# Local attention layers in 32-query blocks over 64 keys, with the row maximum subtracted by TensorE

## The chip, the cores and the metric

The program runs on all 8 cores of one Trainium2 chip. Two cores share each of the four batches: one takes the first 640 tokens, the other the last 640, of which it delivers 384. No core talks to another. The metric is the device time of the slowest core, in microseconds (us).

## The reference, cut to what matters

Two transformer-like blocks are computed over 4 x 1024 tokens of 128 features. Only the last part is touched here: six local layers, each an attention and a feed-forward part with a residual around both. Of the attention of one layer this matters:

```python
q = l2norm(q) * qs;  k = l2norm(k) * ksc          # 16 heads of 64
q = q * cos * scale + rotate_half(q) * sin * scale
k = k * cos * inv + rotate_half(k) * sin * inv    # inv = 1 / scale
# windows of 32 queries; keys: the window before and its own (64)
mask = (it < jb) | (it > jb + 32) | (jb == -1)
sim = where(mask, -max, einsum(q, k) * 8.0)
out = einsum(softmax(sim), v)
```

The feed-forward part is a layer norm, two projections of 341 features, a GELU gate and a projection back to 128.

## The kernel before, in words

The function `windowed_layers` (L264) does all six layers. A core holds 5 tiles of 128 tokens; with 6 layers that makes 30 tiles in sequence. A tile has four items, each of 4 heads, so there are 120 items. Every engine runs one in-order program of rounds (`for i in rounds`). In round i it does a different step of several items: the projections of item i, and steps of items i-2 to i-6, by the constants ROT, SCORE, SCALED, TURN_P and WEIGH; the steps of the tile (Y, SHIFT, NORMED, GATE, GELU, UP, Y2) come every fourth round. Which step stands ahead of which within a round is written out by hand, separately for each engine. Semaphores carry counts of items between the engines.

The path of an item before the change:

- PE projects q and k of four heads (`project`, L396, one 128x512 result in bank psQK) and v (L402) for two halves of 96 keys, since a block is 64 queries over 96 keys (KW = 96).
- ACT squares q and k (L540) and copies v out (L546). DVE multiplies q and k by the rotary tables (`rotate`, L625 and L629, six operations) and sums the squares (L634).
- POOL (`scale_qk`) clamps the sums (L745), adds the rotary products (L749, L751), raises 8 numbers per row to the power -0.5 (L756) and scales k (L759). q stays unscaled: its norm comes in later, as the scale of the exponential.
- PE transposes (L412), ACT copies out (L553, L554), PE adds a mask by a matmul (L422) and multiplies (`score`, L428: 8 matmuls of 64 queries by 96 keys, on four quarters of the array).
- DVE takes maxima and scales them (L639, L643). ACT takes four exponentials, one for each head, each with a read of the accumulated sum (L562). DVE inverts the sums (L647), POOL scales (L739), PE transposes (L439), DVE copies out (L661), PE multiplies by v (L453: 8 matmuls), DVE copies out (L654).
- Every fourth round has one step of a tile on PE: `y2` (L505) and `turn_normed` (L480); `gate` (L485); `y` (L464); `up` (L485) and `shift_tokens` (L473). In the round of `turn_normed`, DVE adds y2 (L701) and takes moments, POOL gives the deviation (L772, L774), DVE normalizes (L683). `hidden` (L694) stands ahead of `shift_tokens`.

I call the four rounds of a tile by these steps: the NORMED round (with y2), the GATE round, the Y round (with GELU on ACT) and the UP round (with SHIFT). psQK, psV, psT and psS are single buffers: `project` of item i waits for `rotate` of item i-1, and `score` for the exponentials of the item before.

## Time and profile before

| what | us |
|---|---|
| median of 3 runs (1679.2 to 1691.88) | 1682.3 |
| the profiled execution | 1684.43 |
| its span, slowest core (6) | 1682.6 |
| its local layers, first projection to the end | 883.7 to 1682.6 |

All rows below are of core 6 of the profiled execution. A row of a timeline gives start, busy time, engine, line, tiles (out<-in), shapes and count; in square brackets stands the idle time before it, and what ended it. The start of a row to the start of the next one on the same engine is what the first one occupies: operations overlap a little, and the busy time is longer than that.

### The profile page before, as it was taken

How to read it: one execution, taken by the hardware profiler on the slowest of the kernel's cores; microseconds unless marked ns; L12 is line 12 of the kernel's file. 1: busy time of each engine (PE TensorE's matmuls, PEld its weight loads, DVE VectorE, ACT ScalarE, POOL GpSimd, SP SyncE). 2: the span in 40 equal slices, each digit the busy share in tenths (PEclk: the TensorE clock that was granted, in tenths of full speed). 3: DMA queues.
4: the chain of work that ended last, by engine and by line, in shares of the span. 5: the costliest groups of instructions: out<-in, count | busy, mean ns of one | idle time of the engine just before them, and what ended most of it. 6: DMA issues, size and time to landing. Idle time of an engine off the chain costs nothing. (4 is left out here: it accounts for less than half of the span.)

```text
span 1682.6 us, 35971 instructions; the slowest of 8 cores (1658.8 to 1682.6 us)
## 1 busy us (share of the span) xinstructions
PE 1335.5 (79%) x13281; PEld 899.1 (53%) x13281; DVE 1147.8 (68%) x2962; ACT 840.5 (50%) x2178; POOL 720.8 (43%) x963
## 2 busy tenths in 40 slices
PE   4369996568996813999948889889889889889886
PEld 3124443445664601566634666666666666666665
DVE  3458888577772472788816777777777777777773
ACT  1112121116664101677715667767767767667662
POOL 1213232011110120000018887778777877787771
PEclk9655555679997765799968999999999999999996
DMA  6130000000000004322131000100100100100000
...
DMA packets 31005, 53.05 MB, mean 32 GB/s; under 512 B 8482, under 2 KB 23086, under 8 KB 29760
## 3 DMA queue, kind: packets, MB, share of 16 engines
...
## 5 line engine op out<-in xcount | busy, mean ns | idle before, releaser
L562 ACT ACTIVATE w_pr<-w_psS,w_nmax,w_rn 128x96 f32<-128x96 f32 x480 | 200.7, 427 | 183.2 <-DVE w_nmax L643 182.8
L756 POOL TENSOR_TENSOR w_rn<-w_ssm,w_half 128x8 f32<-128x8 f32 x120 | 207.8, 1731 | 0.0
L396 PE MATMUL w_psQK<-w_wqkv,w_xsT 128*128 128x512 f32 x240 | 135.8, 649 | 15.1 <-DMA w_scales<-scales_dram 11.3
L625 DVE TENSOR_TENSOR w_tc<-w_psQK,w_rot 128x256 f32<-128x256 f32 x240 | 100.6, 419 | 55.1 <-ACT w_sq L540 55.1
L402 PE MATMUL w_psV<-w_wqkv,w_xsT 128*96 128x256 f32 x480 | 137.0, 412 | 0.0
L1329 ACT ACTIVATE a_prT<-a_psE 128x512 f32<-128x512 f32 (+1 forms) x192 | 100.9, 578 | 61.0 <-PE a_psE L1172 59.7
L402 PEld LDWEIGHTS w_psV<-w_wqkv,w_xsT 128*96 128x96 f32 x480 | 85.3, 178 | 82.6 <-issue 67.0
L629 DVE TENSOR_TENSOR w_tsn<-w_psQK,w_rot 128x128 f32<-128x128 f32 x480 | 114.8, 281 | 0.0
L739 POOL TENSOR_TENSOR w_pr<-w_pr,w_rz 128x384 f32<-128x384 f32 x120 | 99.3, 827 | 18.0 <-DVE w_rz L647 18.0
L1600 DVE CUSTOM_DVE_ANT_0 c_z<-c_ps,c_bt 128x1024 f32<-128x1024 f32 x80 | 97.1, 1215 | 13.8 <-DMA c_bt<-bias 13.6
L731 POOL MEMSET w_kT<- 128x5376 f32 x1 | 4.6, 4578 | 235.4 <-POOLq L73 235.4
L1574 ACT ACTIVATE c_pr<-c_z,c_nmax 128x1024 f32<-128x1024 f32 x80 | 91.3, 1141 | 25.4 <-DVE c_nmax L1600 25.3
L453 PE MATMUL w_psO<-w_prT,w_v 96*64 96x64 f32 x1920 | 82.7, 228 | 18.6 <-DVE XNW L701 17.9
L562 ACT ACTIVATION_READ_ACCUMULATOR w_pr<-w_psS,w_nmax,w_rn 128x1 f32 x480 | 95.2, 198 | 0.0
L1517 PE MATMUL c_ps<-ident,c_pr 128*128 128x128 f32 x640 | 92.7, 291 | 0.0
L1517 PEld LDWEIGHTS c_ps<-ident,c_pr 128*128 128x128 f32 x640 | 72.9, 147 | 36.1 <-issue 32.8
L540 ACT ACTIVATE w_sq<-w_psQK 128x512 f32<-128x512 f32 x120 | 71.9, 599 | 38.1 <-PE w_psQK L396 37.8
L453 PEld LDWEIGHTS w_psO<-w_prT,w_v 96*64 96x64 f32 x1920 | 66.9, 138 | 41.8 <-issue 41.0
L647 DVE RECIPROCAL w_rz<-w_zs 128x4 f32<-128x4 f32 x120 | 21.0, 175 | 98.7 <-ACT w_pr L562 98.7
L751 POOL TENSOR_TENSOR w_kadd<-w_tc,w_tsn 128x256 f32<-128x256 f32 x120 | 87.1, 726 | 0.0
L749 POOL TENSOR_TENSOR w_qk<-w_tc,w_tsn 128x256 f32<-128x256 f32 x120 | 87.1, 726 | 0.0
L759 POOL TENSOR_TENSOR w_qk<-w_kadd,w_rn 128x256 f32<-128x256 f32 x120 | 73.7, 614 | 17.2
...
## 6 DMA issues: line engine op xcount, KB each, us to landing
...
qst<-a_rows SPq DMA_DIRECT2D x128, 2.2 KB
...
```

What stands on the lines that cost most here:

```text
L396: pe.matmul(psQK[:], xsT[:, WIN + t * P:WIN + (t + 1) * P], wqkv[:, b, u, 0:2 * GW], start=True, stop=True)\
L402: mm = pe.matmul(psV[0:KW, p * GW:(p + 1) * GW], xsT[:, at:at + KW], wqkv[:, b, u, 2 * GW:3 * GW], start=True, stop=True, skip_group_check ...
L453: mm = pe.matmul(psO[h % 2 * WD:(h % 2 + 1) * WD, h // 2 * P + p * HALF:h // 2 * P + (p + 1) * HALF], v[:, n % VR, p, h * WD:(h + 1) * WD] ...
L562: e = act.activation(pr[:, n % PRR, h, :], psS[:, h % 2, h // 2 * KW:(h // 2 + 1) * KW], ACT.Exp, bias=nmax[:, n % 2, h:h + 1], scale=rn[: ...
L625: dve.tensor_tensor(tc[:, n % 2, j], qkv[:, j], rot[:, b, t:t + 1, j, 0, :].broadcast_to([P, GH, WD]), ALU.mult)
L629: r = dve.tensor_tensor(tsn[:, n % 2, j, :, a], qkv[:, j, :, z], rot[:, b, t:t + 1, j, 1, a].broadcast_to([P, GH, 32]), ALU.mult)
L739: pool.tensor_tensor(part_, part_, rz[:, n % PRR].rearrange("p (h a) -> p h a", a=1).broadcast_to([P, GH, KW]), ALU.mult).then_inc(s["scal ...
L756: pool.tensor_tensor(rn[:, n % RNR], ssm[:, n % 2], half[:], ALU.pow).then_inc(s["rinv"], 1)
L1329: act.activation(prT[:, j % 2, u, 0:width], psE[n % BANKS][:, 0:width], ACT.Exp).then_inc(s["probs"], 1)
L1517: mm = pe.transpose(psT[k][:, j * P:(j + 1) * P], pr[:, n % RING, c:c + P], ident[:])
L1574: act.activation(pr[:, i % RING], z[:, i % 2], ACT.Exp, bias=nmax[:, i % 2:i % 2 + 1], scale=-1.0)\
L1600: dve.tensor_tensor_reduce(z[:, i % 2], psS(i), bt[:, h % 2, c:c + N], -1.0, 3.0e38, ALU.add, ALU.min, nmax[:, i % 2:i % 2 + 1]).then_inc( ...
```

## The change

Blocks become 32 queries over 64 keys (KW = 64). Four blocks of queries fill the 128 rows of a bank, so that psS holds [2 (head of a pair), 2 (near or far pair), 64] per row. `score` has 16 matmuls of 32 queries by 64 keys on eighths of the array. q is now scaled by its norm too. DVE takes the maxima of all four heads (negated), PE subtracts them by two matmuls with the identity as weights (`subtract_maxima`), and ACT takes one exponential of 128x256. DVE sums it (`sums`). The transposes of the probabilities are two and not four, into free columns of psS. `weigh` has 16 matmuls over 64 keys.

For the norms, ACT makes a guess by Ln and Exp for two items at a time (`guess_norms`, even rounds), and POOL does a Newton step in four small operations (`refine_norms`). `clamp` runs for two items in odd rounds. The rotary products are three DVE operations instead of six, and one POOL addition of 128x512 (`add_turned`) instead of two. The tables of ScalarE are loaded by hand: before the GELU and right behind it. The pipeline gets one round longer (Y2 is 17 behind and not 16), and the order within a round changes on every engine.

```diff
-KW = HALF + WIN
+KW = 2 * WIN
...
-    ROT, SCORE, SCALED, TURN_P, WEIGH = 2, 3, 4, 5, 6
-    FEATURES, Y, SHIFT, NORMED, GATE, GELU, UP, Y2 = -3, 10, 11, 12, 13, 14, 15, 16
-
-    VR, PRR, RNR = 9, 4, 6
+    ROT, SCORE, SCALED, TURN_P, WEIGH = 3, 4, 5, 6, 7
+    FEATURES, Y, SHIFT, NORMED, GATE, GELU, UP, Y2 = -2, 11, 12, 13, 14, 15, 16, 17
...
-        kT = m.sb("kT", [P, NG, 2, WIN + WT * P])
+        qkT = m.sb("qkT", [P, NG, 4, WIN + WT * P])
...
+        turned = m.sb("turned", [P, 3, 2 * GH * WD])
...
-        psQK, psV, psT, psP, psO, psF = (m.ps("ps" + n, [P, 512]) for n in "QK V T P O F".split())
-        psS = m.ps("psS", [P, 2, 512])
+        psQK, psV, psT, psF = (m.ps("ps" + n, [P, 512]) for n in "QK V T F".split())
+        psS, psO = m.ps("psS", [P, 2, 512]), m.ps("psO", [P, 2, 512])
...
+            def values(n):
...
+                for back in range(2):
+                    at = t * P + (1 - back) * WIN
+                    mm = pe.matmul(psV[:, back * GW:(back + 1) * GW], xsT[:, at:at + P], wqkv[:, b, u, 2 * GW:3 * GW],
...
+                if n >= 2:
+                    pe.wait_ge(s["prT_sb"], n - 1)
...
-                    pe.matmul(psS[:, c, 0:2 * KW], identb[:], masks[:, int(t > 0)], start=True, stop=False,
-                              skip_group_check=True)
-
-                for a, p, c in np.ndindex(2, 2, 2):
-                    r = slice(c * WD, (c + 1) * WD)
-                    at = t * P + p * HALF
-                    mm = pe.matmul(psS[p * HALF:(p + 1) * HALF, c, a * KW:(a + 1) * KW],
-                                   qT[r, n % 2, a, p * HALF:(p + 1) * HALF], kT[r, u, a, at:at + KW],
+                    pe.matmul(psS[:, c, 0:P], identb[:], masks[:, int(t > 0)], start=True, stop=False, skip_group_check=True)
+
+                for far, a, odd, c in np.ndindex(2, 2, 2, 2):
+                    r, g, at = slice(c * WD, (c + 1) * WD), 2 * a + odd, t * P + (2 * far + odd) * WIN
+                    mm = pe.matmul(psS[g * WIN:(g + 1) * WIN, c, far * KW:(far + 1) * KW],
+                                   qkT[r, u, a, WIN + at:2 * WIN + at], qkT[r, u, 2 + a, at:at + KW],
                                    start=False, stop=True, skip_group_check=True)
                 mm.then_inc(s["scores"], 1)
 
+            def subtract_maxima(n):
+                pe.wait_ge(s["maxes"], n + 1)
+                for c in range(2):
+                    mm = pe.matmul(psS[:, c, 0:P].rearrange("p (f k) -> p f k", f=2), ident[:],
+                                   nmax[:, n % 2, c].rearrange("p (f a) -> p f a", a=1).broadcast_to([P, 2, KW]),
+                                   start=False, stop=True, skip_group_check=True)
+                mm.then_inc(s["shifted_s"], 1)
...
+                pe.wait_ge(s["probs"], min(n + 2, items))
+                for c in range(2):
+                    mm = pe.transpose(psS[:, c, PT], pr[:, n % 2, c], ident[:])
                 mm.then_inc(s["prT_ps"], 1)
...
+                for a, odd, far, c in np.ndindex(2, 2, 2, 2):
+                    h, keys, q = 2 * a + c, slice(far * KW, (far + 1) * KW), (2 * a + odd) * WIN
+                    mm = pe.matmul(psO[c * WD:(c + 1) * WD, far, q:q + WIN], v[keys, n % VR, 1 - odd, h * WD:(h + 1) * WD],
+                                   prT[keys, n % 2, c, q:q + WIN], start=True, stop=True, skip_group_check=True)
                 mm.then_inc(s["pv"], 1)
...
+                if is_item(i - TURN_P):
+                    turn_p(i - TURN_P)
...
-                if is_item(i - TURN_P):
-                    turn_p(i - TURN_P)
                 if is_item(i - WEIGH):
                     weigh(i - WEIGH)
+                if is_item(i):
+                    values(i)
+                if is_item(i - SCORE):
+                    subtract_maxima(i - SCORE)
...
+            def guess_norms(k):
...
+                act.activation(logs[:, k % 2], ssm[:, k % 2], ACT.Ln).then_inc(s["logs"], 1)
+                act.wait_ge(s["logs"], k + 1)
+                act.activation(guess[:, k % 2], logs[:, k % 2], ACT.Exp, scale=-0.5).then_inc(s["guess"], 1)
...
+                act.activation(qkT[:, u, :, WIN + t * P:WIN + (t + 1) * P], psT[:].rearrange("p (a c) -> p a c", a=4),
+                               ACT.Copy).then_inc(s["qkT_sb"], 1)
...
+            def exponentials(n):
+                act.wait_ge(s["shifted_s"], n + 1)
...
-                act.wait_ge(s["nmaxes"], n + 1)
...
-                for h in range(GH):
-                    e = act.activation(pr[:, n % PRR, h, :], psS[:, h % 2, h // 2 * KW:(h // 2 + 1) * KW], ACT.Exp,
-                                       bias=nmax[:, n % 2, h:h + 1], scale=rn[:, n % RNR, h:h + 1], accum_out=zs[:, n % PRR, h:h + 1])
-                e.then_inc(s["probs"], 1)
+                    act.wait_ge(s["prT_ps"], n - 1)
+                act.activation(pr[:, n % 2], psS[:, :, 0:P], ACT.Exp).then_inc(s["probs"], 1)
...
+                act.preload_act_table_set("gelu_and_others")
...
+                act.preload_act_table_set("natural_log_exp_and_others")
 
             for i in rounds:
+                if is_item(i - SCALED):
+                    exponentials(i - SCALED)
+                if is_pair(i - 2):
+                    guess_norms((i - 2) // 2)
...
-                if is_item(i):
-                    evacuate_v(i)
...
-                if is_item(i - SCORE):
-                    exponentials(i - SCORE)
+                if is_item(i):
+                    evacuate_v(i)
...
-                for j in range(2):
-                    dve.tensor_tensor(tc[:, n % 2, j], qkv[:, j],
-                                      rot[:, b, t:t + 1, j, 0, :].broadcast_to([P, GH, WD]), ALU.mult)
...
-                        r = dve.tensor_tensor(tsn[:, n % 2, j, :, a], qkv[:, j, :, z],
-                                              rot[:, b, t:t + 1, j, 1, a].broadcast_to([P, GH, 32]), ALU.mult)
+                table = rot[:, b, t].rearrange("p (j a) k d -> p j a k d", a=1)
+                dve.tensor_tensor(tc[:, n % 2], qkv, table[:, :, :, 0, :].broadcast_to([P, 2, GH, WD]), ALU.mult)
...
+                    r = dve.tensor_tensor(tsn[:, n % 2, :, :, a], qkv[:, :, :, z],
+                                          table[:, :, :, 1, a].broadcast_to([P, 2, GH, 32]), ALU.mult)
                 r.then_inc(s["rotated"], 1)
...
-                dve.tensor_reduce(ss[:, n % 2], sq[:, n % 2], AX.X, ALU.add).then_inc(s["norms"], 1)
-
...
-                dve.tensor_reduce(rawmax[:, n % 2].rearrange("p (a c) -> p c a", a=2),
-                                  psS[:, :, 0:2 * KW].rearrange("p c (a k) -> p c a k", a=2),
+                    dve.wait_ge(s["shifted_s"], n - 1)
+                dve.tensor_reduce(nmax[:, n % 2], psS[:, :, 0:P].rearrange("p c (f k) -> p c f k", f=2),
                                   AX.X, ALU.max, negate=True).then_inc(s["maxes"], 1)
-                dve.wait_ge(s["maxes"], n + 1)
-                dve.tensor_tensor(nmax[:, n % 2], rawmax[:, n % 2], rn[:, n % RNR, 0:GH], ALU.mult).then_inc(s["nmaxes"], 1)
...
+            def sums(n):
+                dve.wait_ge(s["probs"], n + 1)
...
+                dve.tensor_reduce(zs[:, n % 2], pr[:, n % 2].rearrange("p c (f k) -> p c f k", f=2), AX.X, ALU.add)\
+                    .then_inc(s["zs"], 1)
...
-                dve.tensor_copy(prT[:, n % 2].rearrange("p h c -> p (h c)"), psP[0:KW, :])\
-                    .then_inc(s["prT_sb"], 1)
+                dve.tensor_copy(prT[:, n % 2], psS[:, :, PT]).then_inc(s["prT_sb"], 1)
...
+                if is_item(i - TURN_P):
+                    evacuate_prT(i - TURN_P)
+                if is_item(i):
+                    rotate(i)
+                if is_item(i - SCALED):
+                    sums(i - SCALED)
+                if is_item(i - SCORE):
+                    maxima(i - SCORE)
                 if is_item(i - SCALED):
                     invert(i - SCALED)
-                if is_item(i):
-                    rotate(i)
...
-                if is_item(i - SCORE):
-                    maxima(i - SCORE)
+                if is_item(i):
+                    norms(i)
...
-                if is_item(i - TURN_P):
-                    evacuate_prT(i - TURN_P)
...
+            def clamp(k):
+                pool.wait_ge(s["norms"], 2 * k + 2)
...
+                pool.tensor_scalar(ssm[:, k % 2], ss[:, k % 2], 1e-24, None, ALU.max).then_inc(s["clamped"], 1)
...
+            def add_turned(n):
+
+                pool.wait_ge(s["rotated"], n + 1)
...
+                pool.tensor_tensor(turned[:, n % 3], tc[:, n % 2].rearrange(flat), tsn[:, n % 2].rearrange(flat), ALU.add)\
+                    .then_inc(s["qk_added"], 1)
...
+            def refine_norms(k):
+
+                pool.wait_ge(s["guess"], k + 1)
...
+                pool.tensor_tensor(gg[:], g, g, ALU.mult).then_inc(s["gg"], 1)
...
+                pool.tensor_tensor(xgg[:], gg[:], ssm[:, k % 2], ALU.mult).then_inc(s["xgg"], 1)
...
+                pool.tensor_scalar(corr[:], xgg[:], -0.5, 1.5, ALU.mult, ALU.add).then_inc(s["corr"], 1)
...
+                pool.tensor_tensor(rn[:, k % 2], corr[:], g, ALU.mult).then_inc(s["rinv"], 1)
...
+                pool.wait_ge(s["qk_added"], n + 1)
+                pool.wait_ge(s["rinv"], n // 2 + 1)
...
-                pool.tensor_tensor(qk[:, n % 2, 0:GW], tc[:, n % 2, 0].rearrange("p h d -> p (h d)"),
-                                   tsn[:, n % 2, 0].rearrange("p h d -> p (h d)"), ALU.add)
-                pool.tensor_tensor(kadd[:, n % 2], tc[:, n % 2, 1], tsn[:, n % 2, 1], ALU.add).then_inc(s["qk_added"], 1)
...
-                pool.tensor_tensor(rn[:, n % RNR], ssm[:, n % 2], half[:], ALU.pow).then_inc(s["rinv"], 1)
...
-                                   rn[:, n % RNR, GH:2 * GH].rearrange("p (g a) -> p g a", a=1).broadcast_to([P, GH, WD]),
+                pool.tensor_tensor(qk[:, n % 2].rearrange("p (g d) -> p g d", d=WD),
+                                   turned[:, n % 3].rearrange("p (g d) -> p g d", d=WD),
+                                   rn[:, n // 2 % 2, n % 2].rearrange("p (g a) -> p g a", a=1).broadcast_to([P, 2 * GH, WD]),
                                    ALU.mult).then_inc(s["qk_rot"], 1)
...
-                if is_item(i - SCALED):
-                    scale_p(i - SCALED)
+                if is_pair(i - 2):
+                    refine_norms((i - 2) // 2)
+                if is_item(i - 2):
+                    scale_qk(i - 2)
...
                 if is_item(i):
-                    scale_qk(i)
+                    add_turned(i)
+                if is_item(i - SCALED):
+                    scale_p(i - SCALED)
+                if is_pair(i - 1):
+                    clamp((i - 1) // 2)
...
```

PE, one NORMED round, before. w_psQK and w_psV are the projections, w_psT the transposed q and k, w_psS the scores, w_psP the transposed probabilities, w_psO<-w_prT the weighing and w_psO<-w_w the step y2:

```order
L396 MATMUL w_psQK<-w_wqkv,w_xsT 128x512
L402 MATMUL w_psV<-w_wqkv,w_xsT 96x256 x2
L505 MATMUL w_psO<-w_w,w_hT 128x128 x3
L412 MATMUL w_psT<-ident,w_qk 128x128 x4
L422 MATMUL w_psS<-w_masks,w_identb 128x192 x2
L428 MATMUL w_psS<-w_kT,w_qT 64x96 x8
L439 MATMUL w_psP<-ident,w_pr 96x128 x4
L453 MATMUL w_psO<-w_prT,w_v 64x64 x8
L480 MATMUL w_psF<-ident,w_fn 128x128
```

The same round now:

```order
L398 MATMUL w_psQK<-w_wqkv,w_xsT 128x512
L516 MATMUL w_psO<-w_w,w_hT 128x128 x3
L452 MATMUL w_psS<-ident,w_pr 128x128 x2
L418 MATMUL w_psT<-ident,w_qk 128x128 x4
L430 MATMUL w_psS<-w_masks,w_identb 128x128 x2
L434 MATMUL w_psS<-w_qkT 32x64 x16
L465 MATMUL w_psO<-w_prT,w_v 64x32 x16
L408 MATMUL w_psV<-w_wqkv,w_xsT 128x256 x2
L442 MATMUL w_psS<-w_nmax,ident 128x128 x2
L491 MATMUL w_psF<-ident,w_fn 128x128
```

The transposes of the probabilities have moved to the front, the projection of v behind the weighing, and the subtraction is new.

ACT, the GATE round before, from its squares on (w_sq) to the exponentials (w_pr), the last step of the round:

```order
L540 ACTIVATE w_sq<-w_psQK 128x512
L546 ACTIVATE w_v<-w_psV 96x512
L571 ACTIVATE w_xsT<-w_psF 64x128
L572 ACTIVATE w_xsT<-w_psF 64x128
L553 ACTIVATE w_qT<-w_psT 128x256
L554 ACTIVATE w_kT<-w_psT 128x2x128
L562 ACTIVATE w_pr,w_zs<-w_psS,w_nmax,w_rn 128x96 x4
```

The same round now:

```order
L582 ACTIVATE w_pr<-w_psS 128x256
L568 ACTIVATE w_logs<-w_ssm 128x16
L570 ACTIVATE w_guess<-w_logs 128x16
L555 ACTIVATE w_sq<-w_psQK 128x512
L589 ACTIVATE w_xsT<-w_psF 64x128
L590 ACTIVATE w_xsT<-w_psF 64x128
L575 ACTIVATE w_qkT<-w_psT 128x4x128
L561 ACTIVATE w_v<-w_psV 128x512
```

The exponential now leads the round, and the Ln and the Exp of the norms stand ahead of the squares.

POOL, from the deviation of a NORMED round on, before:

```order
L772 TENSOR_SCALAR w_vr<-w_mv 128x1
L774 TENSOR_TENSOR w_rstd<-w_vr,w_half 128x1
L745 TENSOR_SCALAR w_ssm<-w_ss 128x8
L749 TENSOR_TENSOR w_qk<-w_tc,w_tsn 128x256
L751 TENSOR_TENSOR w_kadd<-w_tc,w_tsn 128x256
L756 TENSOR_TENSOR w_rn<-w_ssm,w_half 128x8
```

And now, to the Newton step of the GATE round:

```order
L824 TENSOR_SCALAR w_vr<-w_mv 128x1
L826 TENSOR_TENSOR w_rstd<-w_vr,w_half 128x1
L782 TENSOR_TENSOR w_turned<-w_tc,w_tsn 128x512
L802 TENSOR_TENSOR w_pr<-w_pr,w_rz 128x256
L774 TENSOR_SCALAR w_ssm<-w_ss 128x16
L791 TENSOR_TENSOR w_gg<-w_guess 128x16
```

The addition, the scaling of the probabilities and the clamp now stand between the deviation and the norms of the next pair.

## Rows read from the trace of the kernel before

**Rows 1.** One source line: the Q/K projection (L396) in its 108 steady rounds
```profile
L396 PE MATMUL w_psQK<-w_wqkv,w_xsT x216: 592/595/1062, 921.4 to 1601.3; 128*128 128x512 f32 x108
```

**Rows 2.** Waits in the steady stage, 921.4 to 1607.2 us (total, times, longest us)
```profile
ACT w_pr L562 <- DVE w_nmax L643: 163.3, 82, 2.8
```

**Rows 3.** Timeline of PE over one tile: start us, us, instructions
```profile
1200.17 1.08 PE L396 MATMUL w_psQK<-w_wqkv,w_xsT 128*128 128x512 f32 x2
...
1201.95 0.83 PE L505 MATMUL w_psO<-w_w,w_hT 128*128 128x128 f32 x6
...
1203.31 0.56 PE L428 MATMUL w_psS<-w_kT,w_qT 64*64 64x96 f32 x16
1203.80 0.64 PE L439 MATMUL w_psP<-ident,w_pr 128*96 128x128 f32 x4
1205.53 0.69 PE L453 MATMUL w_psO<-w_prT,w_v 96*64 96x64 f32 x16 [1.08 <-DVE XNW L701]
...
1207.70 1.02 PE L396 MATMUL w_psQK<-w_wqkv,w_xsT 128*128 128x512 f32 x2
1208.56 1.03 PE L402 MATMUL w_psV<-w_wqkv,w_xsT 128*96 128x256 f32 x4
...
1211.91 0.93 PE L485 MATMUL w_psF<-w_fnT,w_w 128*128 128x128 f32 x6
1212.68 1.02 PE L396 MATMUL w_psQK<-w_wqkv,w_xsT 128*128 128x512 f32 x2
...
1217.29 2.02 PE L464 MATMUL w_psF<-w_wo,w_oT 128*128 128x128 f32 x16 [0.44 <-ACT w_gl L580]
1219.14 1.02 PE L396 MATMUL w_psQK<-w_wqkv,w_xsT 128*128 128x512 f32 x2
...
1224.82 0.41 PE L473 MATMUL w_psF<-w_x,w_shift 128*128 128x64 f32 x2 [0.85 <-DVE w_hT L694]
...
1225.52 1.13 PE L396 MATMUL w_psQK<-w_wqkv,w_xsT 128*128 128x512 f32 x2
```

**Rows 4.** Stretch with a lower granted clock (columns: busy, counts, PEclk, DMA share, GB/s)
```profile
1232.50:1239.20 6.70, 6.70 (x56) 4.73 (x57) 6.01 (x17) 4.07 (x15) 6.56 (x8) 0.75 0.00 0
```

**Rows 5.** Timeline of DVE in the same tile
```profile
1205.11 0.28 DVE L701 TENSOR_TENSOR XNW<-w_psO,w_x1b 128x128 f32<-128x128 f32 x1
...
1207.39 0.42 DVE L654 COPY w_oT<-w_psO 128x256 f32<-128x256 f32 x1
1207.73 0.68 DVE L661 COPY w_prT<-w_psP 96x512 f32<-96x512 f32 x1
...
1209.39 0.43 DVE L625 TENSOR_TENSOR w_tc<-w_psQK,w_rot 128x256 f32<-128x256 f32 x1 [0.59 <-ACT w_sq L540]
...
1210.86 0.68 DVE L634 TENSOR_REDUCE w_ss<-w_sq 128x8 f32<-128x512 f32 x1
1211.45 0.55 DVE L639 TENSOR_REDUCE w_rawmax<-w_psS 128x4 f32<-128x384 f32 x1
...
1223.82 0.85 DVE L694 SCALAR_TENSOR_TENSOR w_hT<-w_psF,w_b,w_gl 128x128 f32<-128x128 f32 x3
```

**Rows 6.** Timeline of ACT in the same tile
```profile
1208.76 0.60 ACT L540 ACTIVATE w_sq<-w_psQK 128x512 f32<-128x512 f32 x1 [0.46 <-PE w_psQK L396]
```

**Rows 7.** Timeline of POOL in the same tile
```profile
1206.30 0.58 POOL L774 TENSOR_TENSOR w_rstd<-w_vr,w_half 128x1 f32<-128x1 f32 x1
```

**Rows 8.** Groups of POOL by shape, whole program (busy us, mean ns, idle)
```profile
L751 POOL TENSOR_TENSOR w_kadd<-w_tc,w_tsn 128x256 f32<-128x256 f32 x120 | 87.1, 726 | 0.0
...
L759 POOL TENSOR_TENSOR w_qk<-w_kadd,w_rn 128x256 f32<-128x256 f32 x120 | 73.7, 614 | 17.2
...
L745 POOL TENSOR_SCALAR w_ssm<-w_ss 128x8 f32<-128x8 f32 x120 | 30.8, 257 | 97.8 <-DVE w_ss L634 95.2
...
L955 POOL TENSOR_TENSOR Ap_vrest<-Ap_kvtok,vparts 128x1024 f32<-128x1024 f32 x1 | 2.7, 2672 | 19.6 <-ACT vparts L940 19.6
```

**Rows 9.** A small ACT operation, from the groups by shape
```profile
L917 ACT ACTIVATE Ap_bqs<-Ap_bq 128x1 f32<-128x1 f32 x1 | 0.2, 203 | 16.7 <-DMA Ap_bs<-Abs_dram 16.7
```

More of the change, by code:

```diff
@@ L293, in windowed_layers @@
         rot = m.sb("rot", [P, 2, WT, 2, 2, WD])
-        masks = m.sb("masks", [P, 2, 2 * KW], BF16)
+        masks = m.sb("masks", [P, 2, P], BF16)
         identb = m.sb("identb", [P, P], BF16)
@@ L344, in is_item, with is_pair @@
             return 0 <= n < items
+        def is_pair(n):
+            return n % 2 == 0 and is_item(n)
         def is_tile(n):
@@ L645, in invert @@
             def invert(n):
[L646 to L647 removed]
+                dve.wait_ge(s["zs"], n + 1)
+                if n >= 2:
+                    dve.wait_ge(s["scaled"], n - 1)
+                dve.reciprocal(rz[:, n % 2], zs[:, n % 2]).then_inc(s["rz"], 1)
             def evacuate_oT(n):
```

111 lines of the change are left out of this document (50 added, 61 removed).

## The prediction

> **What bounds the kernel now.** I read three views, in this order: the starts of the Q/K projection, the waits of the steady stage, and the timelines of one tile. The projection opens each round on PE. In the steady stage it starts 108 times, the first at 921.4 and the last at 1600.8 (its weights): 6.35 us a round, 25.4 a tile of four rounds [rows 1]. The tile from 1200.17 to 1225.52 took 25.35, so it stands for the mean. Its rounds: NORMED 7.53, GATE 4.98, Y 6.46, UP 6.38 [rows 3]. The reader is to see that no engine is full in it. The longest wait is that of ACT's exponentials for DVE's scaled maxima, 163.3 us [rows 2]: the exponentials wait for DVE, the squares stand behind them on ACT, `rotate` on DVE waits for the squares, and the maxima stand behind `rotate`. This ring of ACT and DVE bounds three rounds of four. The change cuts its ACT half from four exponentials to one. The question is therefore which chain is next, and how much shorter it is.
>
> **The prices.** P is the start of a projection. From rows 3: a projection occupies PE for 0.86 (to 1208.56), so a pass of 128 columns costs 0.86 / 8 = 0.11; gate 0.77; y2, busy 0.10 less than gate, 0.67, and up the same six passes; y 1.85; shift 0.70. Four transposes of probabilities take 0.64 to the last result [rows 3]; two take 0.42, and DVE starts 0.05 later: 0.47. From rows 5: 256 columns on DVE occupy 0.34 (1207.39 to 1207.73), 512 columns 0.59 (1210.86 to 1211.45). `rotate` took 1.47 in six operations; in three it takes 0.59 + 2 x 0.34 = 1.27, with its wait 1.30. The squares start 1.06 behind P, and `rotate` follows 0.63 behind their start [rows 5, 6].
>
> **The new ring.** In every round DVE now begins with the copy of the transposed probabilities, and those transposes stand behind the projection on PE. From the transposes on, the chain is: 0.47 to DVE, copy 0.34, `rotate` 1.30, `sums` 0.34, `maxima` with its result and the handover 0.46, then the subtraction on PE (two f32 matmuls of two passes: 0.44), and only then PE's tile step and the next projection. It runs through PE twice and is serial. Maxima and exponentials are no longer on one ring with the squares, but `sums` (new) and the copy now stand ahead of the maxima.
>
> - Y round: 0.86 + 0.47 + 0.34 + 1.30 + 0.34 + 0.46 + 0.44 = 4.21, then y 1.85: 6.06 (before 6.46). y also waits for the GELU, which ended 4.61 behind P before [rows 3]; four exponentials no longer stand ahead of it, so it is hidden. The table loads stay two for a tile; the second now delays the copies of the transposed q and k and of v, which nobody needs within that round.
> - UP round: 0.86 + 0.67 + 0.47 + 0.34 + 1.30 + 0.34 + 0.38 + inversion 0.20 + `hidden` 0.85 [rows 5] + 0.05 + shift 0.70 = 6.16 (before 6.38).
> - NORMED round: 0.86 + 0.67 + 0.47 + 0.34 + 1.30 + 0.34 + 0.38 + 0.20 = 4.56 to the addition of y2 on DVE. Before, the next projection came 2.59 behind that addition (1205.11 to 1207.70) [rows 3, 5]: moments, deviation on POOL, normalizing, one transpose, all unchanged. `weigh`, `values` and the subtraction, which wait for the addition, need 0.62 + 0.86 + 0.44, less than 2.59. Sum 7.15 (before 7.53).
> - GATE round: here a new wait decides. The deviation ends 1.77 behind the addition (1205.11 to 1206.88) [rows 5, 7], at 6.33. Behind it on POOL stand `add_turned`, `scale_p` and `clamp`. The addition of 512 columns has no row: 256 cost 0.73, 1024 cost 2.67 [rows 8]; its bounds are 0.73 and 2.67, and I take the line between them, 1.37. `scale_p` of 256 columns costs 0.61, the clamp 0.26 [rows 8]. Only then may ACT take Ln and Exp, 0.20 each [rows 9], with some 0.20 for handovers: 6.33 + 1.37 + 0.61 + 0.26 + 0.60 = 9.17, less 0.10 of overlap on POOL, 9.07. The squares of the next item stand behind them on ACT, though their data are there at 7.15 + 1.06 = 8.21. So: 9.07 + 0.63 + 1.27 + 0.34 + 0.46 + 0.44 + 0.77 = 12.98, a GATE round of 5.83 (before 4.98).
>
> Sum 7.15 + 5.83 + 6.06 + 6.16 = 25.20. The mean of 25.4 holds rounds at a lower granted clock: the next GATE round shown had PEclk 0.75 and took 6.7 [rows 4]. There the projection or the transposes were late. Now `rotate` waits for the squares to 2.55 behind P anyway, so that a lower clock in this round costs up to 0.3, in half the tiles 0.15: 25.35. What it costs if PE falls to the lower clock more often is not in the rows; its waits in the NORMED round are now nearly one, ahead of `weigh`, of 1.9, instead of 1.08 and another behind.
>
> **Beside this path.** PE's own path from the transposes to the subtraction: `score` waits for the copy of the probabilities (0.47 + 0.41 + 0.05 = 0.93), masks 0.15, scores, weighing, `values` 0.86. Sixteen passes of scores took 0.49 from start to start, four quarters at once [rows 3]. The 32 new ones have 64 columns for 96 and eight parts of the array for four. By columns they need 0.49 x 2 x (64 / 96) / 2 = 0.33. Weighing keeps weights of 64 columns, 32 passes on four parts: 0.62 as before. PE's path is then 2.89, a tie with DVE's 2.91: the cover is thin. If each pass keeps the cost it has now, scores cost 0.98 and weighing up to 1.30. These are the ends, 0.95 and 2.28; I take the lower one, since the four quarters did run at once, and keep the other for the rivals. POOL's Newton step (four small operations, 1.25 with their handovers) and `scale_qk` (1.1) run in GATE and UP rounds under DVE's copy and `rotate`, and end at about 4.3 behind P; `add_turned` then starts at most 0.5 late, and `scale_p` is done before the next transposes.
>
> The Trainium skill, "TensorEngine Tiling (Array Packing)", section Instruction Overhead, says that a matmul carries about 60 cycles of overhead, so that one of few columns costs as much as one of 60. By that rule 64 passes are an estimate of 1.6 us an item rather than 0.95, and the time would be near 1706. The trace does not refuse it: 31 ns a pass for scores, more for weighing.
>
> **The sum.** 29 tiles x (25.35 - 25.40) = -1.5. The pipeline has one more round at its end: nothing at least, at most a bare GATE round of 4.98; the other rounds of the end lose three exponentials each. I take +2. Earlier stages do not change. The profiled execution of 1684.4 would be 1685; the median shown is 2 lower, so I forecast 1683.
>
> **The rivals.**
>
> - *The guess comes in time (faster).* If POOL's chain from the deviation to the clamp is 0.85 shorter, the GATE round is the bare ring, 0.86 + 0.47 + 0.34 + 1.30 + 0.34 + 0.46 + 0.44 + 0.77 = 4.98, and a tile is 24.35 to 24.5: 29 x -0.9 = -26, or 1657. For it: the width-512 addition could cost as little as 0.73. Against it: 1024 columns cost 2.67.
> - *Small matmuls pay by the piece (slower).* If each of the 64 passes costs its 31 to 40 ns, PE's path from the transposes to the subtraction is 2.89 + 1.33 = 4.22. It decides from 0.02 more than 0.95 on. Y +1.3, GATE 1.2 + 4.22 + 0.44 + 0.77 = 6.63, +0.8, UP +0.7, NORMED +0.45: 3.3 a tile, 29 tiles, +95, or 1778. The 60-cycle floor gives Y +0.63, GATE +0.13, UP +0.05: +23, the 1706 above (the same mechanism at half price). For it: no row shows passes below 25 ns each over a whole group. Against: four passes in parallel.
> - *The shorter ring pays in full (faster, the change as its words have it).* If POOL and the copy of the probabilities cost nothing, all rounds lose the three exponentials, some 1.2 a round: 120 x -1.2 = -144, or 1540. Against it: the new chain above is of work already priced.
> - *The lower clock comes in every tile*: one round in each at half clock, +0.3 to +1.0 a tile, 1690 to 1712.
>
> **How the numbers follow.** Forecast (GATE longer, the others shorter, nothing won): 0.42. Guess in time 0.25, full gain 0.03. Pay by the piece, full or half price, 0.20; lower clock or POOL later than priced 0.10. About 1% (17 us) is what a measurement of this kernel tells from no change. Faster 0.28, same 0.43, slower 0.29. The time is that of the forecast, 1683. The range takes in the guess in time and the half-priced pieces and goes half way to the full price: 1648 to 1742; the forecast's own is 1670 to 1698.
>
> **What would show it.** In the changed profile: Y and UP rounds some 0.3 shorter, NORMED near 7.15, GATE near 5.8 with DVE's first rotary product waiting for ACT's squares, and these for POOL's clamp by way of Ln. The 32 passes of scores within 0.35. The wait for the maxima should now be PE's, at the subtraction. It is wrong if 32 scores take 0.6 or more, if GATE rounds are near 5.0, or if PE waits at the transposes of the probabilities for POOL in Y or UP rounds.

## The result, and the profile after

| what | before | after |
|---|---|---|
| median, us | 1682.2 (1677.9 to 1714.9, 18 runs) | 1693.9 (1684.4 to 1771.6, 18 runs) |
| ratio, 95% interval | | 1.005 [1.0031, 1.007] |
| span of the slowest core (6) | 1682.6 | 1690.9 |
| first projection to the last, core 6 | 883.7 to 1625.7 | 884.5 to 1622.8 |
| mean of the 8 cores: first 12 rounds / a tile / last projection to the end | 59.2 / 25.41 / 56.2 | 53.5 / 25.59 / 66.9 |

In some executions of either kernel the cores of one die show a lower granted clock and take longer, more often with the changed one; the medians above hold these executions, the ratios here and below leave them out. The changed kernel is 0.5% slower, some 8 us by the ratio. No single number shows why, since three terms work against each other. By the means of the eight cores of the two profiled executions the first twelve rounds take 5.7 us less, the 107 rounds up to the last projection 4.1 more (679.9 and 683.9), and the stretch behind it 10.7 more: +9.1 in all. A tile is the mean of the 25 that follow the first twelve rounds.

Part 1 of the page of after (busy time, share of the span, instructions):

```profile
PE 1342.9 (79%) x17361; PEld 934.8 (55%) x17361; DVE 1085.9 (64%) x2602; ACT 706.4 (42%) x1341; POOL 564.1 (33%) x903
```

Before it read PE 1335.5 (79%), DVE 1147.8 (68%), ACT 840.5 (50%) and POOL 720.8 (43%). ACT has lost 134 us, POOL 157 and DVE 62, and the time has not followed; PE has gained 7. The waits of the steady stage of after (921 to 1600 us; total, times, longest), which answer to [rows 2]:

```profile
ACT w_v L561 <- PE w_psV L408: 187.0, 83, 4.6
DVE w_prT L693 <- PE w_psS L452: 152.7, 102, 2.8
...
ACT w_sq L555 <- PE w_psQK L398: 86.3, 106, 1.9
...
PE w_psO L465 <- DVE XNW L732: 38.2, 25, 1.7
```

The wait of the exponentials for DVE is gone. The two longest waits are now for PE: ACT for `values` and DVE for the transposed probabilities. So PE has become what the others wait for; at the subtraction PE itself waits for nobody. PE's timeline of after from a NORMED to the Y round, which answers to [rows 3] (start us, busy us, instructions, idle before):

```profile
1205.00 0.67 PE L465 MATMUL w_psO<-w_prT,w_v 64*64 64x32 f32 x32 [1.52 <-DVE XNW L732]
...
1207.91 0.33 PE L491 MATMUL w_psF<-ident,w_fn 128*128 128x128 f32 x1 [0.74 <-DVE w_fn L714]
1208.08 1.02 PE L398 MATMUL w_psQK<-w_wqkv,w_xsT 128*128 128x512 f32 x2
...
1213.19 1.02 PE L398 MATMUL w_psQK<-w_wqkv,w_xsT 128*128 128x512 f32 x2
1214.05 0.38 PE L452 MATMUL w_psS<-ident,w_pr 128*128 128x128 f32 x2
1214.27 0.60 PE L418 MATMUL w_psT<-ident,w_qk 128*128 128x128 f32 x4
1215.04 0.27 PE L430 MATMUL w_psS<-w_masks,w_identb 128*128 128x128 bf16 x2 [0.17 <-DVE w_prT L693]
1215.24 0.46 PE L434 MATMUL w_psS<-w_qkT 64*32 64x64 f32 x32
1215.63 0.67 PE L465 MATMUL w_psO<-w_prT,w_v 64*64 64x32 f32 x32
1216.23 1.13 PE L408 MATMUL w_psV<-w_wqkv,w_xsT 128*128 128x256 f32 x4
1217.19 0.61 PE L442 MATMUL w_psS<-w_nmax,ident 128*128 128x128 f32 x4
1217.64 1.95 PE L475 MATMUL w_psF<-w_wo,w_oT 128*128 128x128 f32 x16
1219.43 1.02 PE L398 MATMUL w_psQK<-w_wqkv,w_xsT 128*128 128x512 f32 x2
```

The tile starts at 1200.25. Its projections give NORMED 7.83, GATE 5.11, Y 6.24; the UP round before it (1194.74 to 1200.25) took 5.51, the next one 5.95. In the Y round the reader can follow PE without a gap but one of 0.17: the masks wait for DVE's copy of the probabilities, then 32 score passes start over 0.39 (1215.24 to 1215.63), 32 weighing passes over 0.60, `values` 0.96, subtraction 0.45, y 1.79.

On core 6 the medians of the 25 tiles are 5.96 (UP), 7.88 (NORMED), 5.33 (GATE) and 6.23 (Y). Of 200 tiles on the eight cores 106 have no stretch at the lower clock (below: tiles at the full clock) and take 25.19 in the mean; 94 have one and take 26.04. Before it was 25.04 (113 tiles) and 25.89 (87).

The surprise stands on DVE and POOL, in the second half of that NORMED round:

```profile
1204.59 0.26 DVE L732 TENSOR_TENSOR XNW<-w_psO,w_x1b 128x128 f32<-128x128 f32 x1
...
1206.36 1.25 DVE L714 TENSOR_SCALAR w_fn<-w_x,w_mv,w_rstd 128x64 f32<-128x64 f32 x1 [0.44 <-POOL w_rstd L826]
1207.53 0.33 DVE L714 TENSOR_SCALAR w_fn<-w_psF,w_mv,w_rstd 128x64 f32<-128x64 f32 x1
```

```profile
1205.45 0.22 POOL L824 TENSOR_SCALAR w_vr<-w_mv 128x1 f32<-128x1 f32 x1 [3.74 <-DVE w_mv L709]
1205.76 0.57 POOL L826 TENSOR_TENSOR w_rstd<-w_vr,w_half 128x1 f32<-128x1 f32 x1
1206.29 1.26 POOL L782 TENSOR_TENSOR w_turned<-w_tc,w_tsn 128x512 f32<-128x512 f32 x1
...
1208.21 0.27 POOL L774 TENSOR_SCALAR w_ssm<-w_ss 128x16 f32<-128x16 f32 x1
1209.07 0.22 POOL L791 TENSOR_TENSOR w_gg<-w_guess 128x16 f32<-128x16 f32 x1 [0.58 <-ACT w_guess L570]
```

DVE's normalizing operation on `w_x` (L714) took 1.25 us. It has 64 columns, and in before, at L683, it took 0.315 in the mean. It starts 0.07 behind POOL's `add_turned` (L782) and ends at 1207.61, 0.06 behind it. Its twin, which reads `w_psF`, took 0.33 while POOL was busy as well. So this operation, which reads SBUF, stood still until POOL's had finished. The Trainium skill, "SBUF — State Buffer", section Who interferes with whom, states that DVE and GpSimd share one pair of SBUF ports, that a `tensor_scalar` can run in a mode that takes the shared pair, and that whoever starts first holds it for the whole instruction while the other blocks. The trace agrees, by the 0.06 between the two ends and by the untouched twin; which mode the operation ran in, the trace does not say.

Not every operation on SBUF is held. The sum of the squares, 512 columns from SBUF, began in the GATE round while the same POOL addition ran (1211.32 to 1212.59), and took 0.65; in the NORMED round, beside nothing of POOL's but its two operations on one column, it took 0.64:

```profile
1211.78 0.65 DVE L658 TENSOR_REDUCE w_ss<-w_sq 128x8 f32<-128x512 f32 x1
```

And the kernel before had such a hold already, in three rounds of four. Its scaled maxima, four columns with two inputs in SBUF, took 0.16 in the NORMED round, with no long POOL operation beside them, and 0.55 in the Y round, where they ended 0.02 behind POOL's addition; the mean of 108 was 0.42:

```profile
1206.35 0.16 DVE L643 TENSOR_TENSOR w_nmax<-w_rawmax,w_rn 128x4 f32<-128x4 f32 x1
1217.62 0.55 DVE L643 TENSOR_TENSOR w_nmax<-w_rawmax,w_rn 128x4 f32<-128x4 f32 x1
```

```profile
1217.42 0.73 POOL L749 TENSOR_TENSOR w_qk<-w_tc,w_tsn 128x256 f32<-128x256 f32 x1
```

The change takes this operation away and puts the normalizing in its place beside POOL.

`add_turned` itself took 1.26 where I had estimated 1.37. The normalizing is on the path: from DVE's addition of y2 to the next projection it is 3.49 (1204.59 to 1208.08) against 2.59 before.

### The profile page after: what moved, and what is told of

Same layout as the page of the kernel before. It is cut to its first block and busy times, and to the rows that moved or that the text cites. A ratio compares the mean times of both kernels' runs of the same rounds, so it can differ in the third digit from the quotient of the medians.

```text
span 1690.9 us, 43406 instructions; the slowest of 8 cores (1667.8 to 1690.9 us)
## 1 busy us (share of the span) xinstructions
PE 1342.9 (79%) x17361; PEld 934.8 (55%) x17361; DVE 1085.9 (64%) x2602; ACT 706.4 (42%) x1341; POOL 564.1 (33%) x903
## 5 line engine op out<-in xcount | busy, mean ns | idle before, releaser
L782 POOL TENSOR_TENSOR w_turned<-w_tc,w_tsn 128x512 f32<-128x512 f32 x120 | 152.2, 1268 | 116.9 <-DVE w_tsn L650 116.9
L408 PE MATMUL w_psV<-w_wqkv,w_xsT 128*128 128x256 f32 x480 | 142.6, 422 | 0.0
L810 POOL TENSOR_TENSOR w_qk<-w_turned,w_rn 128x512 f32<-128x512 f32 x120 | 125.3, 1044 | 8.3 <-issue 0.4
L465 PE MATMUL w_psO<-w_prT,w_v 64*64 64x32 f32 x3840 | 82.9, 225 | 43.0 <-DVE XNW L732 41.5
L408 PEld LDWEIGHTS w_psV<-w_wqkv,w_xsT 128*128 128x128 f32 x480 | 84.6, 196 | 13.8 <-issue 1.8
L650 DVE TENSOR_TENSOR w_tsn<-w_psQK,w_rot 128x256 f32<-128x256 f32 x240 | 89.5, 415 | 0.0
L647 DVE TENSOR_TENSOR w_tc<-w_psQK,w_rot 128x512 f32<-128x512 f32 x120 | 82.4, 686 | 10.3 <-ACT w_sq L555 10.2
L442 PEld LDWEIGHTS w_psS<-w_nmax,ident 128*128 128x128 f32 x480 | 77.5, 205 | 11.1 <-DVE w_nmax L665 3.6
L442 PE MATMUL w_psS<-w_nmax,ident 128*128 128x128 f32 x480 | 79.1, 290 | 2.5 <-DVE w_nmax L665 2.4
L658 DVE TENSOR_REDUCE w_ss<-w_sq 128x8 f32<-128x512 f32 x120 | 78.8, 657 | 0.0
```

Of the source, the lines that this page charges most:

```text
L408: mm = pe.matmul(psV[:, back * GW:(back + 1) * GW], xsT[:, at:at + P], wqkv[:, b, u, 2 * GW:3 * GW], start=True, stop=True, skip_group_che ...
L442: mm = pe.matmul(psS[:, c, 0:P].rearrange("p (f k) -> p f k", f=2), ident[:], nmax[:, n % 2, c].rearrange("p (f a) -> p f a", a=1).broadca ...
L465: mm = pe.matmul(psO[c * WD:(c + 1) * WD, far, q:q + WIN], v[keys, n % VR, 1 - odd, h * WD:(h + 1) * WD], prT[keys, n % 2, c, q:q + WIN], ...
L647: dve.tensor_tensor(tc[:, n % 2], qkv, table[:, :, :, 0, :].broadcast_to([P, 2, GH, WD]), ALU.mult)
L650: r = dve.tensor_tensor(tsn[:, n % 2, :, :, a], qkv[:, :, :, z], table[:, :, :, 1, a].broadcast_to([P, 2, GH, 32]), ALU.mult)
L782: pool.tensor_tensor(turned[:, n % 3], tc[:, n % 2].rearrange(flat), tsn[:, n % 2].rearrange(flat), ALU.add)\
```

## The experiments

All times of rounds are medians of the 25 tiles of one core, unless called means of the eight cores. Runs with a ratio have several executions; b, c, both e, f, h and i have one each, so their rows carry more than their times.

**POOL's deviation behind the additions** (a_dev_last). In the changed kernel, in POOL's loop:

```diff
-                if is_tile(i - NORMED):
-                    deviation((i - NORMED) // NG)
                 if is_item(i):
                     add_turned(i)
                 if is_item(i - SCALED):
                     scale_p(i - SCALED)
+                if is_tile(i - NORMED):
+                    deviation((i - NORMED) // NG)
```

> POOL does add_turned and scale_p ahead of the deviation, not behind it. Theory 1 (shared access: DVE's first normalizing operation takes 1.25 us and not 0.32 because POOL's 1.26 us addition starts just ahead of it): the operation takes about 0.32 again, the NORMED round falls from 7.88 to 7.2 to 7.3, GATE stays at 5.0 to 5.1, 29 tiles x -0.6 = -18 us, near 1676. Theory 2 (the recorded one: Ln and Exp behind POOL's chain hold back the squares of the GATE round): GATE falls, NORMED stays at 7.88, total near the same gain. Rival 3 (PE's own work bounds all rounds): nothing above 5 us.

Measured: 1677.7 in the profiled execution, where after's took 1692.9; a second execution took 1681.3, and before on the same chip 1680.5. These two do not tell a from before. The normalizing took 0.314, NORMED 7.43 and not 7.88, GATE 5.11, Y 6.23, UP 5.96; the mean tile of the eight cores 25.24 and not 25.59. POOL and DVE in its NORMED round:

```profile
1194.94 1.26 POOL L782 TENSOR_TENSOR w_turned<-w_tc,w_tsn 128x512 f32<-128x512 f32 x1 [2.32 <-DVE w_tsn L650]
1196.16 0.61 POOL L802 TENSOR_TENSOR w_pr<-w_pr,w_rz 128x256 f32<-128x256 f32 x1
1196.86 0.22 POOL L824 TENSOR_SCALAR w_vr<-w_mv 128x1 f32<-128x1 f32 x1
1197.17 0.57 POOL L826 TENSOR_TENSOR w_rstd<-w_vr,w_half 128x1 f32<-128x1 f32 x1
```

```profile
1195.52 0.26 DVE L732 TENSOR_TENSOR XNW<-w_psO,w_x1b 128x128 f32<-128x128 f32 x1
...
1197.77 0.31 DVE L714 TENSOR_SCALAR w_fn<-w_x,w_mv,w_rstd 128x64 f32<-128x64 f32 x1 [0.93 <-POOL w_rstd L826]
1198.00 0.34 DVE L714 TENSOR_SCALAR w_fn<-w_psF,w_mv,w_rstd 128x64 f32<-128x64 f32 x1
```

The deviation starts 1.34 behind the addition of y2 (0.86 in after), 0.48 later, and the normalizing is 0.93 shorter: 0.45 in all, as the round shows. Nothing long of POOL's now starts beside it. The round stays above the 7.2 to 7.3 expected, since the deviation comes later.

**The addition held back** (b_hold_add). In the changed kernel `add_turned` of a NORMED round waits for the normalizing:

```diff
+                if is_tile(i - NORMED):
+                    pool.wait_ge(s["fn"], (i - NORMED) // NG + 1)
                 if is_item(i):
                     add_turned(i)
```

> Only a wait is added: in NORMED rounds POOL's addition waits until DVE has normalized. Theory 1: the normalizing operation takes 0.32 instead of 1.25, the NORMED round is near 7.2, and POOL's chain to the clamp starts 0.5 to 0.6 later, so that the squares of the GATE round now do wait for Ln and Exp: GATE 6.0 to 6.5, the two together 13.2 to 13.7. If the long operation has another reason than POOL's access, it stays at 1.25 and NORMED is 8.5 or more.

Measured: normalizing 0.314, NORMED 7.11, GATE 6.34; 1691.3, all as expected of Theory 1. This is the chain that I had forecast (7.15 and 5.83), with the rest of it even later. With the deviation first, either the normalizing or the guess is late; the two cost about the same.

**The guess behind the squares** (c_guess_late), and **both orders together** (d_both, a and c):

```diff
-                if is_pair(i - 2):
-                    guess_norms((i - 2) // 2)
                 if is_item(i):
                     squares(i)
+                if is_pair(i - 2):
+                    guess_norms((i - 2) // 2)
```

> ACT does Ln and Exp of the norms behind the squares, not ahead of them. Theory 2 (recorded): GATE rounds lose what the squares wait, 0.8 us, or 23 us in all. Theory 1: the squares waited only 0.16 us for it, full-clock tiles stay within 0.15 of 25.19.

> Deviation last on POOL and the guess behind the squares. Theory 1: as the first of the two alone within 0.1 us a tile (NORMED 7.2 to 7.3, GATE 5.0). Theory 2: a further 0.5 us or more a tile than with the first alone.

Measured: c 1698.6, NORMED 7.93, GATE 5.25, Y 6.54, normalizing 1.25. d 1686.8, ratio to before 1.004 [1.0025, 1.0055], NORMED 7.43, GATE 5.33, Y 6.54. Neither run met either expectation in full: nothing was won, but at the full clock c's tile is 25.44 (+0.25), and d's mean tile 25.59, 0.35 above a's. Behind the squares the guess makes the Y round 0.3 longer and saves nothing in GATE: the squares of after had waited for it only 0.16, as ACT's rows of that GATE round show:

```profile
1208.52 0.22 ACT L568 ACTIVATE w_logs<-w_ssm 128x16 f32<-128x16 f32 x1 [0.88 <-POOL w_ssm L774]
1208.77 0.22 ACT L570 ACTIVATE w_guess<-w_logs 128x16 f32<-128x16 f32 x1
1209.14 0.60 ACT L555 ACTIVATE w_sq<-w_psQK 128x512 f32<-128x512 f32 x1 [0.16 <-PE w_psQK L398]
```

The Exp ends at 1208.99, and the squares then wait for the projection. My forecast had the guess decide the GATE round; it does not, because the normalizing has already made the projection late.

**More work for PE** (e_after_extra in the changed kernel, e_before_extra in the one before): one half of the projection of v is done twice, 0.44 and 0.43 us an item.

```diff
-                for back in range(2):
+                for back in (0, 0, 1):
```

> The changed kernel with one of its two v matmuls done twice, the same result: 0.43 to 0.48 us more on PE an item. Theory 4 (after the change PE's own path is the bound in the GATE, Y and UP rounds, and DVE's chain ends just before it): each of these grows by 0.4 to 0.5, NORMED by 0 to 0.1, a tile by 1.3, 38 us in all. Rival (DVE's chain bounds, PE has room): a tile grows by under 0.5, 15 us.

> The same second v matmul in the kernel before. PE waits there in the NORMED, Y and UP rounds (1.08 and 1.32, 0.44, 0.85 us), so only the GATE round grows by 0.4: 0.2 to 0.6 a tile, 6 to 17 us.

Measured: 1734.2 and 1680.9, where after's profiled execution took 1692.9 and before 1679.6 on the chip of these two. Mean tile 27.13 (+1.54) and 25.42 (+0.01). By the means of the eight cores the 42 of 200 tiles that stayed at the full clock take 25.98 in the changed kernel (+0.79): GATE 5.65 (+0.44), Y 6.67 (+0.39), UP 5.94 (+0.11), NORMED 7.72 (-0.14). So PE's own path bounds its GATE and Y rounds, as expected, and UP and NORMED take most of the work up. The total of +1.54 is near what I expected, by another cause: 158 tiles had the lower clock instead of 94, and in them it falls on PE's work behind the wait of the NORMED round, whose median is 8.97. In before PE had room: the GATE round grew by 0.44 there too, and the other three gave it back (Y -0.11, UP -0.32, NORMED -0.10).

**The rotary products alone** (g_before_three): the kernel before with only the merged `rotate`. And **the changed kernel with six products** (h_after_six), its mirror.

```diff
-                for j in range(2):
-                    dve.tensor_tensor(tc[:, n % 2, j], qkv[:, j], ...
...
+                dve.tensor_tensor(tc[:, n % 2], qkv, table[:, :, :, 0, :].broadcast_to([P, 2, GH, WD]), ALU.mult)
```

> The kernel before with the rotary products in three DVE operations and nothing else of the change. They stand on its ring of ACT and DVE: 0.20 us less in NORMED, Y and UP rounds, nothing in GATE rounds, which POOL fills: 0.5 to 0.6 a tile, 15 to 17 us, near 1666. Rival (DVE's waits take it up): within 5 us of before.

> The changed kernel with the rotary products in six DVE operations again, 0.20 us more on DVE an item. Theory 4 (PE's own path bounds GATE and Y rounds, 0.2 to 0.25 us behind DVE's chain): GATE and Y stay within 0.1, UP and NORMED grow by 0.1 to 0.25 each, a tile by 0.2 to 0.45, 6 to 13 us. Rival (DVE's chain is the bound, as recorded): each round grows by 0.2, a tile by 0.8, 23 us, the mirror of the 28.7 us that the same edit gave in the kernel before.

Measured: g 1650.9, ratio to before 0.9833 [0.9806, 0.9859], 28.7 us faster than before on its chip, where 15 to 17 were expected, and by the ratios to before some 36 faster than the changed kernel. Its DVE groups in the steady stage, and those of before (busy us, mean ns, idle):

```profile
L628 DVE TENSOR_TENSOR w_tsn<-w_psQK,w_rot 128x256 f32<-128x256 f32 x222 | 82.6, 413 | 0.0
L625 DVE TENSOR_TENSOR w_tc<-w_psQK,w_rot 128x512 f32<-128x512 f32 x111 | 76.6, 690 | 44.0 <-ACT w_sq L540 44.0
```

```profile
L629 DVE TENSOR_TENSOR w_tsn<-w_psQK,w_rot 128x128 f32<-128x128 f32 x428 | 102.4, 281 | 0.0
L625 DVE TENSOR_TENSOR w_tc<-w_psQK,w_rot 128x256 f32<-128x256 f32 x214 | 89.7, 419 | 46.1 <-ACT w_sq L540 46.1
```

Per item the busy time falls from 2 x 419 + 4 x 281 = 1962 to 690 + 2 x 413 = 1516 ns. Tiles at the full clock take 24.15 (25.04), and 40 of 200 tiles have the lower clock, not 87. By the medians Y has 5.99 (6.47), NORMED 6.88 (7.08) and UP 6.04 (6.24), so that Y gave more than the expected 0.20. h took 1701.7 in a single execution, after's profiled one 1692.9; mean tile 26.10 (+0.51), just above the expected 0.2 to 0.45. By its mean tile the same edit is worth 0.95 in the old pipeline and 0.51 in the new one; by the tiles at the full clock 0.89 and 0.22, since 125 tiles of h have the lower clock, not 94. In h NORMED is 8.18 (+0.30), UP 6.15 (+0.19) and Y 6.28 (+0.05): in the Y round PE has covered it.

**The old power for the norms** (f_pow): in the changed kernel POOL raises 16 numbers to the power -0.5, and `guess_norms` and the Newton step are gone.

> The changed kernel with POOL's power of 16 numbers a row for two items in place of Ln, Exp and the Newton step. By 1.73 us for 8 numbers and 0.58 for one the power costs 3.0. If POOL's chain still ends behind the transposes of the Y round, that round grows by 0.5 to 0.8 and nothing else does: 15 to 23 us. If ACT's waits for the clamp bounded anything, GATE rounds fall instead.

Measured, in one execution: 1697.2, mean tile 25.81 (+0.22), NORMED 7.90, GATE 5.27, Y 6.23 in the median but 6.69 in the mean, UP 5.96. The power takes 2.93 us for a pair. The place was right, the Y round, where tiles at the full clock have 6.71 (+0.43, a little under the 0.5 to 0.8 expected). Ln, Exp and Newton are worth 0.2 a tile, and more in the first twelve rounds: these take 58.5 with the power, by the means of the eight cores, and 53.5 in after.

**The table of the GELU ahead of its wait** (i_table_early in the changed kernel, j_dev_table on top of a). The rows behind the last projection show what it is for. PEclk stands behind the counts; the cut points are the starts of y of the last two tiles:

```profile
1622.80:1648.70 25.90, 22.15 (x424) 18.15 (x423) 12.91 (x40) 11.56 (x22) 9.43 (x17) 0.87 0.01 2
1648.70:1665.60 16.90, 11.10 (x142) 9.33 (x140) 5.13 (x18) 3.25 (x7) 1.94 (x5) 0.65 0.01 2
1665.60:1690.90 25.30, 12.18 (x51) 10.08 (x51) 4.88 (x16) 4.57 (x6) 1.24 (x3) 0.57 0.04 13
```

```profile
1625.70:1645.10 19.40, 17.17 (x195) 13.31 (x195) 11.53 (x37) 12.57 (x46) 10.32 (x14) 0.82 0.01 2
1645.10:1657.20 12.10, 8.60 (x95) 7.23 (x96) 6.26 (x19) 5.10 (x13) 2.05 (x4) 0.96 0.01 1
1657.20:1682.60 25.40, 13.64 (x51) 11.20 (x51) 4.88 (x16) 0.87 (x3) 1.25 (x3) 0.50 0.05 13
```

Behind y of the last tile both need 25.3. Ahead of it after needs 42.8 and before 31.5. ACT's rows of after and of before at that place:

```profile
1663.26 1.28 ACT L597 ACT_TABLE_LOAD   x1 [13.61 <-PE w_psF L496]
```

```profile
1649.51 1.28 ACT L580 ACT_TABLE_LOAD   x1 [1.45 <-DVE w_hT L694]
1656.18 0.87 ACT L580 ACTIVATE w_gl<-w_psF,w_b 128x128 f32<-128x128 f32 x3 [5.39 <-PE w_psF L485]
```

In before the load of the table ends 5.39 ahead of the GELU's input. In after it stands behind the wait for that input: 1.28 more on a path that nothing else covers.

```diff
             def gelu(T):
+                act.preload_act_table_set("gelu_and_others")
...
-                act.preload_act_table_set("gelu_and_others")
...
-                act.preload_act_table_set("natural_log_exp_and_others")
+                if NG * T + GELU < items + SCALED:
+                    act.preload_act_table_set("natural_log_exp_and_others")
```

> The changed kernel with the hand-written load of the GELU table ahead of ACT's wait for the gate, and no load back for the last two tiles. Theory 5 (part of the longer end of the program is the table load that now stands behind that wait, 1.28 us each for the last two tiles): from the last projection to the end 66.9 becomes 63.5 to 64.5, the steady tile stays within 0.1. Rival (the end is long only for its extra round and the lower clock): 66 to 67.5.

> The changed kernel with both: deviation behind add_turned and scale_p on POOL, and the early table load. Theory 1 and 5 together: tile near 25.2, end near 64: 1672 to 1677, just faster than before by 0.2 to 0.5%, but over 20 us behind the kernel before with three rotary products. If it is near 1650, the blocks were worth something after all.

The last two tiles also do without the load back. Measured: i, one execution, 1705.3, in which cores 4 to 7 had a clock of 0.823 to 0.829 and cores 0 to 3 one of 0.847 to 0.853. On cores 0 to 3 the end took 62.3 in the mean, against 66.8 on the same cores of after. j took 1672.7, ratio to before 0.9964 [0.9952, 0.9976]; its end has a mean of 62.5 on the eight cores, a's 65.3. So the late load and the load back cost 2.8 to 4.5 us at the end; the two loads are 2.6 of it, and the two edits were not tried apart. j is the best form of the change that I ran, 0.4% faster than before, and g is still 1.3% ahead of it by the ratios, 22 us.

## Why the prediction was right in size and wrong in its steps

No measurable change was forecast, 1683, and 1693.9 came, within the range. Of the prediction's own signs of being wrong one came: GATE rounds near 5.0. The tile at full clock came out at 25.19 for 25.20. That agreement is worth little: its four rounds were off by +0.7, -0.7, +0.2 and -0.2.

- **NORMED, 7.15 forecast, 7.88 measured. This is the step that failed**: "moments, deviation on POOL, normalizing, one transpose, all unchanged". I had seen that `add_turned` now stands right behind the deviation, and asked only what it delays on POOL. It holds DVE's normalizing for 0.93. a_dev_last and b_hold_add, which part the two in different ways, both bring it back to 0.314, and b gives 7.11. At the full clock b's round is 6.91 by the means of the eight cores, before's 7.18 and after's 7.86: without the hold NORMED would have been shorter than before. The first half of the round was right: the addition of y2 comes 4.34 behind P for 4.56.
- **GATE, 5.83 forecast, 5.11 in the tile shown, 5.21 in the mean of those at the full clock.** It follows from the first. The guess is ready when the forecast said (1208.99 less 1204.59 is 4.40 behind the addition, for 4.51), but the projection is late, and the squares wait only 0.16. c_guess_late confirms it: the squares ahead of the guess gain nothing in GATE. b has the forecast order of waits, with the sum of NORMED and GATE at 13.45 for 12.98.
- **Y, 6.06 forecast, 6.23.** The tie of PE and DVE broke to PE: from the transposes to the subtraction PE needs 3.14 (1214.05 to 1217.19) for 2.89. The terms that were off: `values` 0.96 for 0.86, masks and scores 0.59 for 0.48, the copy 0.99 behind the transposes for 0.93. The cover called thin was none, and the wait at the subtraction, forecast for PE, never came.
- **UP, 6.16 forecast, 5.96.** Inversion and `hidden` together reach to the shift in 1.07 (1223.62 to 1224.69 on DVE and PE), for 1.10. The rest is in the small terms ahead of them: transposes 0.42 for 0.47, products 1.26 for 1.30, maxima 0.33 for 0.38, and 0.04 in all the others together.
- **Small matmuls pay by the piece: refuted.** 32 passes of scores start over 0.39, for 0.33 by columns and 0.98 by the piece; 32 of weighing over 0.60 for 0.62. The estimate from the 60 cycles of the Trainium skill ("TensorEngine Tiling (Array Packing)", section Instruction Overhead), 1.6 for the 64 passes, is refused as well: they took 0.99.
- **The lower clock, 0.15 a tile forecast, 0.40 measured (25.59 less 25.19).** A tile with such a stretch costs 0.85 more, in before as in after, and about half of the tiles have one. The argument was that `rotate` waits for the squares anyway. With the guess early that cover is gone. The tile from 1245.99 shows it, first in the window of the lower clock (PEclk 0.51, its level of 1.2 GHz), then in PE's rows around it. Ahead of it PE had waited 1.52 for DVE's addition of y2, and worked for 1.05 again:

```profile
1257.80:1261.30 3.50, 3.50 (x11) 2.34 (x10) 2.24 (x4) 1.42 (x4) 2.76 (x6) 0.51 0.00 0
```

```profile
1256.75 0.67 PE L465 MATMUL w_psO<-w_prT,w_v 64*64 64x32 f32 x32 [1.52 <-DVE XNW L732]
1257.35 1.64 PE L408 MATMUL w_psV<-w_wqkv,w_xsT 128*128 128x256 f32 x4
...
1259.93 1.68 PE L398 MATMUL w_psQK<-w_wqkv,w_xsT 128*128 128x512 f32 x2
1261.45 0.38 PE L452 MATMUL w_psS<-ident,w_pr 128*128 128x128 f32 x2
```

The projection now occupies 1.52 for 0.86, and that GATE round took 5.77 for 5.11, the same 0.66 more.

- **The end, +2 forecast, +10.7 measured.** I had allowed one bare round. The table load stands exposed, 1.28 for each of the last tiles (with it moved and the load back left out, i and j save 4.5 and 2.8), and the lower clock holds for longer there: on core 6 40.6 of 68.1 us against 33.2 of 56.9. How the remainder divides between the round and the clock was not tried.
- **The first rounds, nothing forecast, -5.7.** I had costed the steady tile and the end alone. In these twelve rounds the pipeline fills. Most of their gain is POOL's power: with it back, in f_pow, they take 5 us more, with the six products, in h, 1.6 more.

The sum: the rounds between start and end +4.1 for the -1.5 of 29 x -0.05 (+5.6), the end +10.7 for +2 (+8.7), the start -5.7 for 0. Together 8.6 more than the +0.5 forecast, the 9.1 of the traces.

**Where the expected gain went.** The merged products alone would have given 28.7 us. The rounds of the tiles at the full clock, means of the eight cores, show where the rest of the change gave it back:

| | NORMED | GATE | Y | UP | tile |
|---|---|---|---|---|---|
| before (113 of 200 tiles) | 7.18 | 4.97 | 6.58 | 6.30 | 25.04 |
| g_before_three (160) | 6.97 | 4.97 | 6.25 | 5.96 | 24.15 |
| after (106) | 7.86 | 5.21 | 6.28 | 5.83 | 25.19 |

Against g the changed kernel loses 0.89 in NORMED, which is the hold of 0.93, and 0.24 in GATE; Y and UP are level with g within 0.13. Behind the hold PE is the next bound in GATE and Y (e_after_extra), with a subtraction (0.45) and a longer `values` on its path in every round and a wait for DVE's copy (0.17) in three of four. ACT is busy 134 us less, and no round became shorter than in g by more than 0.13. That is the part shown. Whether the single exponential or the new blocks would pay on top of g, without the rest, was not tried.

The 0.89 that merged products save in such a tile is in part more than their own time. NORMED and UP fall by 0.21 and 0.34, near the 0.20 expected. In the GATE round of g the scaled maxima mostly start before POOL's addition does, and take 0.28 in the mean, not the 0.61 of before. The exponentials wait for them, and the squares of the Y round, which stand behind the exponentials on ACT, start 1.35 behind P and not 1.79. That fits the 0.33 that Y saves, but no run parts the two. Why the stretches of the lower clock become fewer stays open.
